# Earlier release of the output scatters, and a last tile finished in column halves

## The chip, the cores and the metric

One core of one Trainium2 chip runs the whole program. The metric is the time of the device in microseconds for one execution; a smaller one is better. The text uses the engines' short names: PE is the matrix engine (TensorE), DVE is VectorE, ACT is ScalarE, POOL is GpSimd, SP is the sync engine that issues loads. An engine has a sequencer, which waits on semaphores and issues, and the unit that does the work; "POOLq" is POOL's sequencer.

## The reference

128 images are cut into 196 patches each; with a class token that makes 197 tokens of 128 values. The tokens pass a linear state-space layer, and then a mixture of six experts, of which each token takes one. What this change touches is the end of the expert layer:

```python
xn = _layernorm(expert_in, gamma)                    # rows of one expert
hidden = gelu(einsum('ebcd,edh->ebch', xn, w1))      # 128 -> 512
expert_out = einsum('ebch,ehd->ebcd', hidden, w2)    # 512 -> 128
out = einsum('ebcd,bnec->bnd', expert_out, combine)  # times the token's gate
h = h + out                                          # the token's own row
```

So for every one of the 25,216 tokens: h + gate * (gelu(norm(h) @ w1) @ w2), written to the token's row of the output.

## The kernel before

The first part of the program (to about 490 us) makes the tokens and sorts their rows into one list per expert in device memory. The second part, with which this document deals, walks over those lists in 52 tiles (`NT`) of 512 rows, numbered 0 to 51. A tile is one expert's, or two half tiles of two experts (`paired`). Tiles 0 to 17 and 48 to 51 are written out, the others run in a loop of six.

Every engine has its own instruction stream, written by hand in the order in which it is to run; semaphores alone tie the streams together. A product is made of three matmuls, because operands are split into a high and a low part (high*high, low*high, high*low). For a tile k the work is:

- PE: rows turned (`turn`), then the first layer in four chunks c = 0..3 of 128 hidden values (`first_layer`, lines 685 to 688; 694 to 700 for paired tiles), each into its own PSUM bank (`ps_ht`, `ps_ut`, two of `ps_bu`; together `ps_g`).
- ACT: for every chunk a gelu that is rounded (line 905, the high part) and a gelu in full (line 906, in place in PSUM).
- DVE: the difference of the two is the low part (`low`, line 1460).
- PE: the second layer adds the four chunks into `ps_oo` or `ps_rank`; ACT copies the sum (`copy_y`, line 895, tile name `u_b`); PE turns it back (`back`, line 717, into `ps_rank`).
- DVE: `combine` casts the rows' places in the output to integers (line 1446) and then makes the result in four quarters of 128 rows, gate * y + h (line 1449, tile name `xm`).
- POOL: `store_tile` writes the four quarters with one indirect DMA each (line 1655), a scatter to the rows that the places name. Its sequencer waits for the places and for `combined` (the end of the fourth quarter), adds to a semaphore (line 1647), waits until an earlier tile's results have left, adds to another (line 1651) and issues the four scatters. Only for the last tile is each scatter released by its own quarter.

The streams are interleaved: PE turns tile k-1 back, and DVE combines it, in the middle of tile k. So DVE's step for tile k is: subtraction of chunk 0, the combining of tile k-1, subtractions of chunks 1, 2 and 3, with the preparation of later tiles in between. After tile 51 only its own turning back and combining are left. At the end SP waits until every scatter has landed.

Of the kernel before, what the change touches and what calls it, by code (L numbers as in the profile page):

```python
# [17 lines left out]
ALU = mybir.AluOpType  # L18
ACT = mybir.ActivationFunctionType
# [8 lines left out]
HID = 128  # L28
# [23 lines left out]
V = 6  # L52
# [36 lines left out]
def build(nc, x_main, x_tail, w_main, w_tail, w_tails, marks, cls, vecs, pos, b_ri, c_hp, c_ph, wg, w1, w2, consts, out):  # L89
    with ExitStack() as ctx:  # L90
# [193 lines left out]
        results_left, last_parts = sem("results_left"), sem("last_parts")  # L284

        block = ctx.enter_context(nc.Block())

# [57 lines left out]
        def slot(q, lag):  # L345
            return (q - lag) % U


        @block.sync
        def _(sp):  # L350
# [122 lines left out]
        def _(pe):  # L473
# [246 lines left out]
            def first_layer(k, v, chunks):  # L720
                w, w2nd = w_t[:, v % 3], w_t[:, 3]
                moving = (xn_t[:, 0, :], xn_t[:, 1, :])
                for c in chunks:
# [7 lines left out]
                                             True, True, xtl_ready, k + 1)  # L731
                    last.then_inc(up_ready, 1)

            def begin(k, v, g):

                pe.wait_ge(w_tile_landed[v], g * 16 + 16)
                if paired(k, v):
                    pe.wait_ge(pair_landed, pairs_upto(v, g) * 16)

                pe.wait_ge(xth_ready, k + 1)  # L740
                first_layer(k, v, [0, 1])

            def tile(k, v, g):
                fixed = isinstance(k, int)
                nv, ng = (v + 1) % V, g + (v + 1) // V
                if fixed and k == 1:
# [5 lines left out]
                first_layer(k, v, range(2, FC))  # L752
# [5 lines left out]
                wait(pe, yt_copied, k - 1)  # L758
                for c in range(FC):
# [12 lines left out]
                if not (fixed and k == NT - 1):  # L772
                    begin(k + 1, nv, ng)
# [2 lines left out]
                step(m, (m - 1) % U)  # L776
            close_first()
            for_tiles(pe, tile)
            back(NT - 1, (NT - 1) % V)


        @block.scalar
        def _(act):
# [113 lines left out]
            def tile(k, v, g):  # L897
                fixed = isinstance(k, int)
                if not (fixed and k == 0):
                    copy_y(k - 1, (v - 1) % V)  # L900
                for c in range(FC):
                    act.wait_ge(up_ready, k * FC + (c + 1))

                    wait(act, down_done, k * FC + (c + 1 - FC))
                    act.activation(hidden[:, 0, c, :], ps_g[c], ACT.Gelu).then_inc(high_done, 1)  # L905
                    act.activation(ps_g[c], ps_g[c], ACT.Gelu).then_inc(gelu_done, 1)  # L906
                if not (fixed and k == NT - 1):
                    turned_high(k + 1, (v + 1) % V)
# [6 lines left out]
            step(NQ + 2, (NQ + 1) % U)  # L915
            act.activation(warm[:], zeros[:, 0:1], ACT.Gelu)
            for_tiles(act, tile)
            copy_y(NT - 1, (NT - 1) % V)


        @block.vector
        def _(dve):
# [520 lines left out]
            def combine(k, v):  # L1443

                wait(dve, results_left, k + (1 - V))
                dve.tensor_copy(place_i[:, v, :], lt[:, v, :, HID + 3]).then_inc(placei_ready, 1)
                dve.wait_ge(y_ready, k + 1)
                for j in range(TJ):
                    one = dve.scalar_tensor_tensor(out=res[:, v, j, :], in0=ps_y[:, j * 128:(j + 1) * 128],  # L1449
                                                   scalar=lt[:, v, j, HID + 2:HID + 3], in1=lt[:, v, j, 0:HID],  # L1450
                                                   op0=ALU.mult, op1=ALU.add)
                    if isinstance(k, int) and k == NT - 1:
                        one.then_inc(last_parts, 1)
                    elif j == TJ - 1:
                        one.then_inc(combined, 1)

            def low(k, v, c):
                dve.wait_ge(gelu_done, k * FC + (c + 1))
# [3 lines left out]
            def tile(k, v, g):  # L1462
                fixed = isinstance(k, int)
                pv, nv, v2, g2 = (v - 1) % V, (v + 1) % V, (v + 2) % V, g + (v + 2) // V
                combines, follows, prepares = not (fixed and k == 0), not (fixed and k == NT - 1), not (fixed and k >= NT - 2)
                low(k, v, 0)
                if combines:
                    combine(k - 1, pv)
                if fixed and k == 0:
                    last_moments()  # L1470
                    last_top()
                low(k, v, 1)
                if fixed and k == 0:
                    last_choice()
                if fixed and k == 1:
                    last_shift()
                low(k, v, 2)
                if prepares:
# [243 lines left out]
```

## Time and profile before

| what | value |
|---|---|
| median of 3 runs | 829.17 us (828.3 to 829.68) |
| the profiled execution | 829.04 us, its span 827.2 us |
| busy share of PE, DVE, POOL, ACT | 98%, 82%, 71%, 57% |
| tiles of the expert layer | 52, one every 6.4 to 6.5 us |

The span goes from the first to the last instruction on the chip; 1.84 us of the execution lie outside it. PE is busy nearly all the time, but PE's last instruction ends at 817.25 us, and the span at 827.2 us. What lies behind is POOL's.

### The profile page before, as it was taken

To read this page: it belongs to the slowest core of one execution; us is meant where nothing else is said; L and a number is where in the kernel's file an instruction comes from. 1 tells how busy PE (TensorE), PEld (TensorE's weight loads), DVE (VectorE), ACT (ScalarE), POOL (GpSimd) and SP (SyncE) were. 2 spreads that over 40 slices of the span, in tenths; PEclk is the share of its full clock that TensorE was granted. 3 is DMA by queue.
4 is the path that set the end of the run, shared out by engine and by line. 5 is a ranking of instruction groups with operands and counts; after the bars stand their busy time and mean duration, and the time that the engine had idled before them with its cause. 6 is when DMAs were issued, how large, how long until landed. Compare 5 with 4: busy or idle time off the path is not lost.

```text
span 827.2 us, 21863 instructions
## 1 busy us (share of the span) xinstructions
PE 811.4 (98%) x6216; PEld 759.4 (92%) x6216; DVE 677.7 (82%) x3001; ACT 472.8 (57%) x1050; POOL 585.4 (71%) x739
## 2 busy tenths in 40 slices
PE   9999999999999999999999999999999999999994
PEld 8999999999999999999999878888888888888883
DVE  6788888888888888888788888878888888888783
ACT  3433443434433444434443478788887888877883
POOL 1367887878887888778877787777766665565665
PEclk9999999999999999999999999999999999999997
DMA  9554455454455445544451649778888888888860
GB/s 274 175 189 152 146 178 188 163 173 144 169 179 182 144 148 205 172 148 169 163 179 40 225 169 316 243 256 317 311 311 298 289 303 300 296 295 282 302 233 29
DMA packets 75597, 174.88 MB, mean 211 GB/s; under 512 B 11378, under 2 KB 50059, under 8 KB 61202
## 3 DMA queue, kind: packets, MB, share of 16 engines
q1 hardware_dynamic: 61438, 147.34, 51.2%
q0 software_dynamic: 12960, 26.26, 9.5%
q10 hardware_dynamic: 1140, 0.65, 0.3%
q8 instruction: 19, 0.31, 0.1%
q14 instruction: 40, 0.33, 0.1%
HBM read 77.91 MB, written 28.84 MB: 129 GB/s over the span
## 4 chain that ended last, share of the span: by engine, by line
PE 93%; DVE 3%; POOL 1%; issue 1%; ACT 1%; POOLq 0%; DVEq 0%; ACTq 0%
PE ps_h L528 20%; PE ps_oo L551 6%; PE ps_bu L612 5%; PE ps_h L529 5%; PE ps_oo L554 5%; PE ps_oo L553 5%; PE ps_oo L688 4%; PE ps_oo L685 4%; PE ps_oo L686 4%; PE ps_rank L717 3%; PE ps_h L708 3%; PE ps_bu L617 3%; PE ps_ut L587 2%; PE ps_bu L688 2%; PE ps_bu L685 2%; PE ps_bu L686 2%
## 5 line engine op out<-in xcount | busy, mean ns | idle before, releaser
L1655 POOL DMA_INDIRECT out<-xm,place_i x208 | 203.1, 976 | 110.1 <-issue 94.1
L1514 POOL DMA_INDIRECT lists<-rows,dest x197 | 197.4, 1002 | 55.1 <-issue 47.5
L821 ACT ACTIVATE u_b<-h_b,nmr,rs 128x128 f32<-128x128 f32 x197 | 81.3, 483 | 244.5 <-DVE nmr L1128 244.5
L528 PE MATMUL ps_h<-wm,xm 128*128 128x128 f32 x1568 | 207.9, 275 | 0.0
L528 PEld LDWEIGHTS ps_h<-wm,xm 128*128 128x128 f32 x1568 | 191.9, 192 | 0.0
L1498 POOL TENSOR_TENSOR rows<-ve,half_t 128x8 f32<-128x8 f32 (+1 forms) x50 | 82.1, 1642 | 4.2
L1460 DVE TENSOR_TENSOR hidden<-ps_ht,hidden 128x512 fp32r<-128x512 f32 x52 | 36.0, 692 | 55.9 <-ACT ps_ht L906 55.7
L529 PE MATMUL ps_h<-wt,xt 85*128 85x128 f32 x392 | 75.7, 274 | 0.0
L1460 DVE TENSOR_TENSOR hidden<-ps_bu,hidden 128x512 fp32r<-128x512 f32 x104 | 71.3, 686 | 1.2 <-ACT ps_bu L906 0.3
L905 ACT ACTIVATE hidden<-ps_bu 128x512 fp32r<-128x512 f32 x104 | 61.9, 595 | 9.3 <-PE ps_bu L688 6.3
L688 PE MATMUL ps_oo<-hidden,w_t 128*128 128x512 f32 x156 | 62.1, 398 | 0.6 <-DVE hidden L1460 0.6
L1107 DVE TENSOR_SCALAR h_b<-xm 128x128 f32<-128x128 f32 x200 | 62.6, 377 | 0.0
L685 PE MATMUL ps_oo<-hidden,w_t 128*128 128x512 f32 x156 | 61.7, 396 | 0.4 <-ACT hidden L905 0.4
L906 ACT ACTIVATE ps_bu<-ps_bu 128x512 f32<-128x512 f32 x104 | 62.1, 597 | 0.0
L686 PE MATMUL ps_oo<-hidden,w_t 128*128 128x512 f32 x156 | 61.6, 395 | 0.0
L1449 DVE SCALAR_TENSOR_TENSOR xm<-ps_rank,xm 128x128 f32<-128x128 f32 x208 | 58.2, 343 | 1.7 <-PE ps_rank L717 1.7
L529 PEld LDWEIGHTS ps_h<-wt,xt 85*128 85x128 f32 x392 | 59.5, 191 | 0.0
L612 PE MATMUL ps_bu<-hidden 128*128 128x256 f32 x392 | 58.6, 292 | 0.7 <-ACT hidden L840 0.7
L1498 POOL TENSOR_TENSOR ve<-mv,eps_t 128x4 f32<-128x4 f32 (+1 forms) x100 | 19.6, 196 | 54.6 <-DVE mv L1135 48.0
L895 ACT ACTIVATE u_b<-ps_oo 128x512 f32<-128x512 f32 x52 | 31.1, 598 | 44.3 <-PE ps_oo L688 33.7
L1498 POOL TENSOR_TENSOR rs<-ve,half_t 128x4 f32<-128x4 f32 (+1 forms) x50 | 51.3, 1026 | 3.9
L612 PEld LDWEIGHTS ps_bu<-hidden 128*128 128x128 f32 x392 | 49.5, 188 | 0.9 <-ACT hidden L840 0.9
(304 smaller groups left out, 2272.3 us busy)
## 6 DMA issues: line engine op xcount, KB each, us to landing
w_t<-w_all SPq DMA_DIRECT2D x65, 1024.0 KB, 4.9
xm<-x_main SPq DMA_DIRECT2D x47, 1024.0 KB
xm<-lists SPq DMA_DIRECT2D x39, 264.0 KB, 4.6
xt<-x_tail SPq DMA_DIRECT2D x49, 160.0 KB
xm<-lists SPq DMA_DIRECT2D x26, 132.0 KB
out<-xm,place_i POOLq DMA_INDIRECT x208
lists<-rows,dest POOLq DMA_INDIRECT x197, 3.8
raw<-w SPq DMA_DIRECT2D x12, 256.0 KB, 5.3
```

Source lines behind the costliest of these rows:

```text
L528: pe.matmul(ps_h[:, rows_t], xm[:, XSLOT[q], c, rows_t], wm[:, c, :], start=(c == 0), stop=False)
L529: last = pe.matmul(ps_h[:, rows_t], xt[:, XSLOT[q], rows_t], wt[:, XSLOT[q], :], start=False, stop=True)
L612: pe.matmul(ps_bu[:, c, 0:2 * B].rearrange("p (k b) -> p k b", k=2), bt[:, part, c, w, :], u[:, 0, 1 - w], start=(part == 0 and w == 0), s ...
L685: pe.matmul(out_ap, wh, xh, start=start, stop=False)
L686: pe.matmul(out_ap, wl, xh, start=False, stop=False)
L688: return pe.matmul(out_ap, wh, xl, start=False, stop=stop)
L821: last = act.activation(u_b[:, t, :], h_b[:, XSLOT[slot(q, 1)], t, :], ACT.Identity, bias=nmr1[:, t:t + 1], scale=rs1[:, t:t + 1])
L1107: last = dve.tensor_scalar(xn[:, j, :], lt[:, v, j, 0:HID], lt[:, v, j, HID:HID + 1], lt[:, v, j, HID + 1:HID + 2], ALU.mult, ALU.add)
L1460: dve.tensor_tensor(hidden[:, 1, c, :], ps_g[c], hidden[:, 0, c, :].bitcast(F32), ALU.subtract).then_inc(low_done, 1)
L1498: return pool.tensor_tensor(o, x, y, op)
L1514: pool.indirect_dma_start(out=lists, out_offset=bass.IndirectOffsetOnAxis(ap=dest[:, qs, t:t + 1], axis=0), in_=rows[:, qs, t, R_H:R_H + L ...
L1655: pool.indirect_dma_start(out=out, out_offset=bass.IndirectOffsetOnAxis(ap=place_i[:, v, j:j + 1], axis=0), in_=res[:, v, j, :], in_offset ...
```

## The change

Three things are altered. In every tile each of the four scatters is released by its own quarter: the first three quarters add to a semaphore `quartered`, the fourth to `combined`, and POOL waits for each just ahead of its scatter, with one addition to `pool_passed` in between. In the last tile's step on DVE, the combining of tile 50 stands ahead of the subtraction of chunk 0. And the last tile is finished by halves of its columns (256 rows of the tile each): the two halves of chunk 3 lie in two banks, their gelus and subtractions are made half by half, the second layer puts the two halves into two banks, the copy is made in two parts, and each quarter is turned back into a bank of its own and released by itself.

```diff
@@ PE
+            def down_by_halves(k, v):
+                w, w2nd = w_t[:, v % 3], w_t[:, 3]
+                sides = (slice(0, HALF), slice(HALF, TILE))
+                outs = (ps_yt[v % 2][:, sides[0]], ps_yt[(v + 1) % 2][:, sides[1]])
+                weights = (w, w2nd if paired(k, v) else w)
+                pe.wait_ge(yt_copied, k)
+                for c in range(FC):
+                    if c < FC - 1:
+                        pe.wait_ge(high_done, k * FC + (c + 1))
+                    for h in range(2):
+                        if c == FC - 1:
+                            pe.wait_ge(high_done, k * FC + (c + 1 + h))
+                        xh, xl = hidden[:, 0, c, sides[h]], hidden[:, 1, c, sides[h]]
+                        wh, wl = weights[h][:, 2, c, :], weights[h][:, 3, c, :]
+                        pe.matmul(outs[h], wh, xh, start=(c == 0), stop=False)
+                        pe.matmul(outs[h], wl, xh, start=False, stop=False)
+                        pe.wait_ge(low_done, k * FC + (c + 1 + (h if c == FC - 1 else 0)))
+                        last = pe.matmul(outs[h], wh, xl, start=False, stop=(c == FC - 1))
+                        if c == FC - 1 or h == 1:
+                            last.then_inc(down_done, 1)
+            def back_by_halves(k):
+                for h in range(2):
+                    pe.wait_ge(yt_copied, k + 1 + h)
+                    for j in (2 * h, 2 * h + 1):
+                        pe.transpose(ps_g[j][:, 0:128], y_t[:, j * 128:(j + 1) * 128], ident).then_inc(y_ready, 1)
...
-            back(NT - 1, (NT - 1) % V)
+            back_by_halves(NT - 1)
@@ ACT
+                    if fixed and k == NT - 1 and c == FC - 1:
+                        wait(act, down_done, k * FC + (c + 1 - FC))
+                        for h in range(2):
+                            act.wait_ge(up_ready, k * FC + (c + 1 + h))
+                            act.activation(hidden[:, 0, c, side_of(h)], last_up(h), ACT.Gelu).then_inc(high_done, 1)
+                            act.activation(last_up(h), last_up(h), ACT.Gelu).then_inc(gelu_done, 1)
+                        break
...
-            copy_y(NT - 1, (NT - 1) % V)
+            for h in range(2):
+                side = slice(h * HALF, (h + 1) * HALF)
+                act.wait_ge(down_done, NT * FC + h)
+                if h == 0:
+                    act.wait_ge(y_ready, NT - 1)
+                act.activation(y_t[:, side], ps_yt[(NT - 1 + h) % V % 2][:, side], ACT.Copy).then_inc(yt_copied, 1)
@@ DVE
-                    if isinstance(k, int) and k == NT - 1:
-                        one.then_inc(last_parts, 1)
-                    elif j == TJ - 1:
+                    if j == TJ - 1:
                         one.then_inc(combined, 1)
+                    else:
+                        one.then_inc(quartered, 1)
...
+                if fixed and k == NT - 1:
+                    combine(k - 1, pv)
                 low(k, v, 0)
-                if combines:
+                if combines and not (fixed and k == NT - 1):
                     combine(k - 1, pv)
...
-                low(k, v, 3)
+                if fixed and k == NT - 1:
+                    low_by_halves(k, v, FC - 1)
+                else:
+                    low(k, v, 3)
...
-            combine(NT - 1, (NT - 1) % V)
+            combine_quarters(NT - 1, (NT - 1) % V)
@@ POOL, store_tile
-                last = fixed and k == NT - 1
                 pool.wait_ge(placei_ready, k + 1)
-                if not last:
-                    pool.wait_ge(combined, k + 1)
                 pool.sem_inc(pool_passed, 1)
                 if not (fixed and k < 2):
 
                     pool.wait_ge(stored[(v - 2) % V], (g if v < 2 else g + 1) * (16 * TJ))
                     pool.sem_inc(results_left, 1)
                 for j in range(TJ):
-                    if last:
-                        pool.wait_ge(last_parts, j + 1)
+                    if j == TJ - 1:
+                        pool.wait_ge(combined, k + 1)
+                    else:
+                        pool.wait_ge(quartered, k * (TJ - 1) + (j + 1))
+                    pool.sem_inc(pool_passed, 1)
                     pool.indirect_dma_start(
```

The functions left out of the diff do the same split elsewhere: `up_by_halves` makes chunk 3 of tile 51's first layer in halves of 256 columns, `low_by_halves` subtracts them, `combine_quarters` waits for each turned quarter by itself.

How the instructions stand on DVE at the end of the program, before: the step of tile 51 (from the first subtraction into `hidden`) and what follows it.

```order
L1460 TENSOR_TENSOR hidden<-ps_ht,hidden 128x512 [waits gelu_done]
L1446 CAST place_i<-xm 128x4 [waits results_left]
L1449 SCALAR_TENSOR_TENSOR xm<-ps_rank,xm 128x128 [waits y_ready]
L1449 SCALAR_TENSOR_TENSOR xm<-ps_rank,xm 128x128 x3
L1460 TENSOR_TENSOR hidden<-ps_ut,hidden 128x512 [waits gelu_done]
L1460 TENSOR_TENSOR hidden<-ps_bu,hidden 128x512 [waits gelu_done] x2
L1446 CAST place_i<-xm 128x4 [waits results_left]
L1449 SCALAR_TENSOR_TENSOR xm<-ps_rank,xm 128x128 [waits y_ready]
L1449 SCALAR_TENSOR_TENSOR xm<-ps_rank,xm 128x128 x3
```

The same place now; line 1515 is the cast and 1518 the quarters of tile 50, 1550 and 1544 the subtractions, 1529 and 1532 the cast and quarters of tile 51:

```order
L1515 CAST place_i<-xm 128x4 [waits results_left]
L1518 SCALAR_TENSOR_TENSOR xm<-ps_rank,xm 128x128 [waits y_ready]
L1518 SCALAR_TENSOR_TENSOR xm<-ps_rank,xm 128x128 x3
L1550 TENSOR_TENSOR hidden<-ps_ht,hidden 128x512 [waits gelu_done]
L1550 TENSOR_TENSOR hidden<-ps_ut,hidden 128x512 [waits gelu_done]
L1550 TENSOR_TENSOR hidden<-ps_bu,hidden 128x512 [waits gelu_done]
L1544 TENSOR_TENSOR hidden<-ps_bu,hidden 128x256 [waits gelu_done]
L1544 TENSOR_TENSOR hidden<-ps_h,hidden 128x256 [waits gelu_done]
L1529 CAST place_i<-xm 128x4 [waits results_left]
L1532 SCALAR_TENSOR_TENSOR xm<-ps_ht,xm 128x128 [waits y_ready]
L1532 SCALAR_TENSOR_TENSOR xm<-ps_ut,xm 128x128 [waits y_ready]
L1532 SCALAR_TENSOR_TENSOR xm<-ps_bu,xm 128x128 [waits y_ready] x2
```

The cast and the four quarters of tile 50 have moved ahead of the subtraction of chunk 0, the last subtraction has become two of half the columns, and each quarter of tile 51 reads a bank of its own.

On POOL the scatters of tiles 48 to 51, the last instructions of the stream, stood before as:

```order
L1655 DMA out<-xm,place_i 25216x128 [waits placei_ready,combined,stored4]
L1655 DMA out<-xm,place_i 25216x128 x3
L1655 DMA out<-xm,place_i 25216x128 [waits placei_ready,combined,stored5]
L1655 DMA out<-xm,place_i 25216x128 x3
L1655 DMA out<-xm,place_i 25216x128 [waits placei_ready,combined,stored0]
L1655 DMA out<-xm,place_i 25216x128 x3
L1655 DMA out<-xm,place_i 25216x128 [waits placei_ready,stored1,last_parts]
L1655 DMA out<-xm,place_i 25216x128 [waits last_parts] x3
```

And now (line 1750 is the scatter), the last three of these tiles:

```order
L1750 DMA out<-xm,place_i 25216x128 [waits placei_ready,stored5,quartered]
L1750 DMA out<-xm,place_i 25216x128 [waits quartered] x2
L1750 DMA out<-xm,place_i 25216x128 [waits combined]
L1750 DMA out<-xm,place_i 25216x128 [waits placei_ready,stored0,quartered]
L1750 DMA out<-xm,place_i 25216x128 [waits quartered] x2
L1750 DMA out<-xm,place_i 25216x128 [waits combined]
L1750 DMA out<-xm,place_i 25216x128 [waits placei_ready,stored1,quartered]
L1750 DMA out<-xm,place_i 25216x128 [waits quartered] x2
L1750 DMA out<-xm,place_i 25216x128 [waits combined]
```

No scatter has moved; the first of each tile waits for the first quarter where it waited for the fourth, and the three behind it have waits of their own.

## Rows read from the trace of the kernel before

**Rows 1.** The page: instructions of one line as count | busy us, mean ns | idle.

```profile
PE 811.4 (98%) x6216; PEld 759.4 (92%) x6216; DVE 677.7 (82%) x3001; ACT 472.8 (57%) x1050; POOL 585.4 (71%) x739
...
L1449 DVE SCALAR_TENSOR_TENSOR xm<-ps_rank,xm 128x128 f32<-128x128 f32 x208 | 58.2, 343 | 1.7 <-PE ps_rank L717 1.7
```

**Rows 2.** The chain that ended last, its end: start us, us, what.

```profile
815.67 0.25 PE ps_oo L688
...
817.29 0.35 DVE xm L1449
...
823.54 0.97 POOL out L1655
```

**Rows 3.** Timeline of POOL: start us, us, instruction [idle before it <- what ended that].

```profile
801.70 1.04 POOL L1655 DMA_INDIRECT out<-xm,place_i  x1 [1.84 <-issue]
...
807.85 0.97 POOL L1655 DMA_INDIRECT out<-xm,place_i  x1 [1.28 <-DVE xm L1449]
...
814.60 0.97 POOL L1655 DMA_INDIRECT out<-xm,place_i  x1 [1.95 <-issue]
...
818.44 0.97 POOL L1655 DMA_INDIRECT out<-xm,place_i  x1 [0.30 <-DVE xm L1449]
819.71 0.97 POOL L1655 DMA_INDIRECT out<-xm,place_i  x1 [0.30 <-issue]
...
823.54 0.97 POOL L1655 DMA_INDIRECT out<-xm,place_i  x1 [0.30 <-issue]
```

**Rows 4.** Busy time by engine in the stretch behind the last scatter's start.

```profile
823.54:827.20 3.66, 0.00 (x0) 0.00 (x0) 0.00 (x0) 0.00 (x0) 0.97 (x1) 0.50 0.11 36
```

**Rows 5.** Timeline of DVE, columns as in rows 3.

```profile
801.56 0.33 DVE L1107 TENSOR_SCALAR h_b<-xm 128x128 f32<-128x128 f32 x1
...
805.77 1.12 DVE L1449 SCALAR_TENSOR_TENSOR xm<-ps_rank,xm 128x128 f32<-128x128 f32 x4
...
811.55 0.69 DVE L1460 TENSOR_TENSOR hidden<-ps_ht,hidden 128x512 fp32r<-128x512 f32 x1 [1.85 <-ACT ps_ht L906]
812.16 0.16 DVE L1446 CAST place_i<-xm 128x4 uint32<-128x4 f32 x1
812.23 1.12 DVE L1449 SCALAR_TENSOR_TENSOR xm<-ps_rank,xm 128x128 f32<-128x128 f32 x4
813.26 0.68 DVE L1460 TENSOR_TENSOR hidden<-ps_ut,hidden 128x512 fp32r<-128x512 f32 x1
813.86 1.39 DVE L1460 TENSOR_TENSOR hidden<-ps_bu,hidden 128x512 fp32r<-128x512 f32 x2
815.16 0.40 DVE L1446 CAST place_i<-xm 128x4 uint32<-128x4 f32 x1
817.29 1.13 DVE L1449 SCALAR_TENSOR_TENSOR xm<-ps_rank,xm 128x128 f32<-128x128 f32 x4 [1.72 <-PE ps_rank L717]
```

**Rows 6.** Lines 1647, 1651, 1655, four stretches: ns min/median/max, first and last start.

```profile
L1647 POOLq EVENT_SEMAPHORE  x1: 1037/1037/1037, 812.4 to 812.4; - x1
...
L1655 POOLq MOVE  x1: 29/29/29, 813.5 to 813.5; - x1
...
L1647 POOLq EVENT_SEMAPHORE  x1: 17/17/17, 816.0 to 816.0; - x1
...
L1655 POOL DMA_INDIRECT out<-xm,place_i x41: 969/972/1039, 759.9 to 823.5; - x41
```

**Rows 7.** Timeline of PE and ACT in tile 51's step.

```profile
810.92 0.60 PE L717 MATMUL ps_rank<-cst,u_b 128*128 128x128 f32 x4
...
813.91 0.61 ACT L906 ACTIVATE ps_bu<-ps_bu 128x512 f32<-128x512 f32 x1
...
815.94 0.60 ACT L895 ACTIVATE u_b<-ps_oo 128x512 f32<-128x512 f32 x1 [1.42 <-PE ps_oo L688]
...
816.59 0.66 PE L717 MATMUL ps_rank<-cst,u_b 128*128 128x128 f32 x4 [0.69 <-ACT u_b L895]
```

**Rows 8.** Lines with shapes kept apart: a DVE instruction of 256 columns from PSUM.

```profile
L949 DVE TENSOR_TENSOR rows<-ps_oo,h_b 128x256 f32<-128x256 f32 x98 | 40.8, 417 | 0.0
```

More of the change, by code:

```diff
@@ L283, in build @@
         stored = [sem(f"stored{v}") for v in range(V)]
[L284 removed]
+        results_left, quartered = sem("results_left"), sem("quartered")
         block = ctx.enter_context(nc.Block())
@@ L346, in slot, with side_of, last_up @@
             return (q - lag) % U
+        def side_of(h):
+            return slice(h * HALF, (h + 1) * HALF)
+        def last_up(h):
+            return (ps_g[FC - 1], ps_xt)[h][:, side_of(h)]
         @block.sync
@@ L732, in first_layer, with up_by_halves @@
                     last.then_inc(up_ready, 1)
+            def down_by_halves(k, v):
[23 more added lines that the diff above has]
+                        pe.transpose(ps_g[j][:, 0:128], y_t[:, j * 128:(j + 1) * 128], ident).then_inc(y_ready, 1)
+            def up_by_halves(k, v):
+                c = FC - 1
+                w, w2nd = w_t[:, v % 3], w_t[:, 3]
+                weights = (w, w2nd if paired(k, v) else w)
+                pe.wait_ge(low_done, k * FC + (c + 1 - FC))
+                pe.wait_ge(xtl_ready, k + 1)
+                for h in range(2):
+                    wh, wl = weights[h][:, 0, c, :], weights[h][:, 1, c, :]
+                    xh, xl = xn_t[:, 0, side_of(h)], xn_t[:, 1, side_of(h)]
+                    pe.matmul(last_up(h), wh, xh, start=True, stop=False)
+                    pe.matmul(last_up(h), wl, xh, start=False, stop=False)
+                    pe.matmul(last_up(h), wh, xl, start=False, stop=True).then_inc(up_ready, 1)
             def begin(k, v, g):
@@ L751, in tile @@
                     turn(k + 1, nv)
-                first_layer(k, v, range(2, FC))
+                if fixed and k == NT - 1:
+                    first_layer(k, v, [2])
+                    up_by_halves(k, v)
+                else:
+                    first_layer(k, v, range(2, FC))
                 if fixed and k == 0:
@@ L758, in tile @@
                 wait(pe, yt_copied, k - 1)
+                if fixed and k == NT - 1:
+                    down_by_halves(k, v)
+                    return
                 for c in range(FC):
@@ L917, in _ @@
             for_tiles(act, tile)
-            copy_y(NT - 1, (NT - 1) % V)
+            for h in range(2):
+                side = slice(h * HALF, (h + 1) * HALF)
[3 more added lines that the diff above has]
+                act.activation(y_t[:, side], ps_yt[(NT - 1 + h) % V % 2][:, side], ACT.Copy).then_inc(yt_copied, 1)
         @block.vector
@@ L1451, in combine, with combine_quarters, low_by_halves @@
                                                    op0=ALU.mult, op1=ALU.add)
-                    if isinstance(k, int) and k == NT - 1:
-                        one.then_inc(last_parts, 1)
-                    elif j == TJ - 1:
+                    if j == TJ - 1:
                         one.then_inc(combined, 1)
+                    else:
+                        one.then_inc(quartered, 1)
+            def combine_quarters(k, v):
+                wait(dve, results_left, k + (1 - V))
+                dve.tensor_copy(place_i[:, v, :], lt[:, v, :, HID + 3]).then_inc(placei_ready, 1)
+                for j in range(TJ):
+                    dve.wait_ge(y_ready, k + 1 + j)
+                    one = dve.scalar_tensor_tensor(out=res[:, v, j, :], in0=ps_g[j][:, 0:128],
+                                                   scalar=lt[:, v, j, HID + 2:HID + 3], in1=lt[:, v, j, 0:HID],
+                                                   op0=ALU.mult, op1=ALU.add)
+                    if j == TJ - 1:
+                        one.then_inc(combined, 1)
+                    else:
+                        one.then_inc(quartered, 1)
+            def low_by_halves(k, v, c):
+                for h in range(2):
+                    side = slice(h * HALF, (h + 1) * HALF)
+                    dve.wait_ge(gelu_done, k * FC + (c + 1 + h))
+                    dve.tensor_tensor(hidden[:, 1, c, side], last_up(h), hidden[:, 0, c, side].bitcast(F32),
+                                      ALU.subtract).then_inc(low_done, 1)
             def low(k, v, c):
@@ L1465, in tile @@
                 combines, follows, prepares = not (fixed and k == 0), not (fixed and k == NT - 1), not (fixed and k >= NT - 2)
+                if fixed and k == NT - 1:
+                    combine(k - 1, pv)
                 low(k, v, 0)
-                if combines:
+                if combines and not (fixed and k == NT - 1):
                     combine(k - 1, pv)
@@ L1479, in tile @@
                     normalise(k + 2, v2, g2, [0])
-                low(k, v, 3)
+                if fixed and k == NT - 1:
+                    low_by_halves(k, v, FC - 1)
+                else:
+                    low(k, v, 3)
                 if follows:
@@ L1652, in store_tile @@
                 for j in range(TJ):
-                    if last:
-                        pool.wait_ge(last_parts, j + 1)
+                    if j == TJ - 1:
+                        pool.wait_ge(combined, k + 1)
+                    else:
+                        pool.wait_ge(quartered, k * (TJ - 1) + (j + 1))
+                    pool.sem_inc(pool_passed, 1)
                     pool.indirect_dma_start(
```

## The prediction

> **What bounds the kernel now.** I read the page first, for the engines' shares: PE is busy for 98% of the span [rows 1]. A change that leaves PE's work alone in the tiles can save only where PE is not the bound, so next I looked at where the chain of waits ends. PE's last product of the second layer comes at 815.67, and from there the chain goes through the copy, the turning back and one combining, and then stays on POOL's scatters to the last one at 823.54 [rows 2]. The reader is to see that PE has finished (816.59 + 0.66 = 817.25 [rows 7]) ten microseconds ahead of the end of the span at 827.20 [rows 4].
>
> POOL's timeline tells why. The first scatter of tile 50 starts at 814.60, the first of tile 51 at 819.71, the last of all at 823.54 [rows 3]. That is eight scatters on end: (823.54 - 814.60) / 7 = 1.277 us from one to the next, 0.97 of it busy and 0.30 idle, and the same over the border of the two tiles (818.44 to 819.71 is 1.27). Tile 51's first quarter is released early enough: its combining begins at 817.29 [rows 5], a quarter takes 0.35 [rows 2], and at 817.64 the unit still has tile 50's fourth, at 818.44, ahead of it. So the end is not set by tile 51 but by the moment at which tile 50's *first* scatter starts: end of span = that start + 8.94 (seven steps) + 3.66 (from the last start to the end [rows 4]). As long as the eight stay unbroken, what that start gains, the program gains.
>
> That start waits for the whole combining of tile 50, which ends at 812.23 + 1.12 = 813.35 [rows 5], 1.25 ahead of 814.60. The combining in turn stands behind the subtraction of chunk 0, which DVE took at 811.55 although PE had turned tile 50 back by 810.92 + 0.60 = 811.52 [rows 5, 7].
>
> **The change part by part.**
>
> *Tile 50 combined ahead of the first subtraction.* DVE is idle for 1.85 ahead of 811.55 [rows 5], so the cast (0.16 alone) falls into that idle time. The first quarter can begin 0.04 behind PE's turning (817.25 to 817.29 in tile 51 [rows 5, 7]), at 811.56 where it began at 812.23: 0.67 earlier.
>
> *Release by quarter.* Its end is 811.56 + 0.35 = 811.91; the wait so far ended with the fourth quarter. Against 813.35 the release comes 1.44 earlier.
>
> *From release to start.* Tile 50 shows 1.25 for this, tile 49 shows 807.85 - (805.77 + 1.12) = 0.96 [rows 3, 5]. The sequencer's rows show what lies in it: its wait ends at 812.4 + 1.04, and the first step of the scatter's issue comes at 813.5 [rows 6], with the second addition (line 1651) between them. In the new order that addition and its wait stand ahead of the release, and only the addition that does the waiting remains; I estimate 0.1 saved from those two times. So 1.15 or 0.86. The idle time ahead of a tile's first scatter is of the same two kinds: tiles 48 and 50 (801.70, 814.60) have 1.84 and 1.95 that no semaphore in the profile ends, tile 49 has 1.28 ended by DVE [rows 3]. I take tile 50's own value, 1.15. First start: 811.91 + 1.15 = 813.06, that is 1.54 earlier than 814.60; with the shorter one 812.77, or 1.83. With nothing saved by the order of the additions it is 1.44.
>
> *Is the unit free then?* Tile 49's first quarter ends at 805.77 + 0.35 = 806.12; its first scatter starts by 807.27 at the latest and the fourth 3.83 later, at 811.10; that one has ended at 812.07, and another could start 0.30 later, at 812.37. It is free.
>
> *The added waits and additions.* Each scatter has now a wait and an addition ahead of it on POOL's sequencer. Behind a wait stand all later scatters and nothing else; who waits for them are later tiles' results, and at the end SP. Two additions of tile 51 were made at 816.0, in the middle of a running scatter and with others still to come [rows 6], and the border with these two additions costs the same 1.27 as the other gaps [rows 3]; four scatters of the last tile had waits of their own already and kept 1.277. Lower bound: nothing. Upper bound: the whole event-to-issue step of 0.1 on each of the eight, 0.8. I take nothing. In the tiles before, POOL needs 4 x 1.277 = 5.1 of the 6.4 to 6.5 of a tile, so even 0.1 for each stays hidden there, and PE keeps the pace; earlier scatters in those tiles gain nothing.
>
> *Tile 51 by halves.* If the eight start at 813.06, tile 51's first scatter is due at 813.06 + 4 x 1.277 = 818.17, and its quarter has to be ready by 818.17 - 1.15 = 817.02 (or 817.31 with 0.86). In the old order it would be ready at 817.64 and break the chain by 0.33 to 0.62. So the halves are needed. DVE: behind the combining the subtractions begin at 811.56 + 1.03 (812.23 to 813.26 [rows 5]) = 812.59 and follow each other by 0.60; the third ends at about 814.5, the half ones, at 0.417 for 256 columns [rows 8], at about 814.8 and 815.2. Unhalved the last ended at 813.86 + 1.39 = 815.25 [rows 5], so moving the combining ahead makes the last one no later; the first one, 1.04 later, costs PE about 0.1 at its third matmul of chunk 0, where it had 0.1 at chunk 1. PE: the first half of the sum is ready three half matmuls ahead of its end; a whole one takes 0.25 [rows 2], so 0.35 ahead of 815.91: 815.56 to 815.65. ACT's gelus are no limit, the last ended at 814.52 [rows 7]. Half a copy takes between 0.3 and the 0.60 of a whole one [rows 7], PE then 0.05 and a third of a microsecond for the first turning, DVE 0.04 + 0.35: ready at 816.6 to 817.0. That is within 817.02, by little at the upper bound. The second half follows 0.4 behind, and its quarters are due only 2.55 later. Cost or gain beyond that: nothing, as POOL hides it.
>
> The sum: 829.04 - 0.67 - 0.77 - 0.10 = 827.50 for the profiled execution, which stands 0.13 under the median of 829.17; against the median 827.63, or -0.19%.
>
> One rule speaks against early release. 801.70 is the longest of 41 scatters, 1.039 against a median of 0.972 [rows 3, 6], and DVE's preparation at 801.56 runs over its start; the cast at 815.16 took 0.40 where the one at 812.16 took 0.16, and ended at 815.56 as the scatter begun at 814.60 ended [rows 3, 5]. The Trainium skill, "SBUF — State Buffer", section "Who interferes with whom", says that DVE in its two-port modes and GpSimd lock each other out of a shared pair of ports for a whole instruction. The trace agrees that something holds one up for the other; a scatter loses 0.07 at most there. By the rule a scatter could be held for a whole 0.33 of a preparation, but beside the scatters of tiles 50 and 51 no preparation is left.
>
> **The rivals.**
>
> *The shorter wait for tile 50.* If the long value belongs to the code's layout and not to the tile, the new instructions may bring 0.86: 829.17 - 1.83 = 827.34. For it: the same line shows both values. Against: tiles 48 and 50 are of one kind, and tile 50's value is the long one.
>
> *Tile 51's first quarter late.* If the halves bring less than 0.35, the eight break at the border and the gain is that of an unhalved end: 1.54 - 0.33 = 1.21, 827.96. For it: 0.02 of room at the bounds taken together. Against: the middle of my values leaves 0.2 or more.
>
> *Scatters held up by DVE.* Eight at 0.07 each would take 0.54: 828.17. Against: in the stretch of tiles 50 and 51 DVE does subtractions and combinings from PSUM, beside which the present scatters keep 0.97.
>
> *Slower: the additions put the scatters in line.* Should an addition wait for the scatter ahead of it to end, each step would be 0.97 and then 0.86 from issue to start, 1.83 instead of 1.277: seven steps lose 3.9, and with 1.54 gained the end comes 2.3 later, 831.5; in the tiles 4 x 1.83 = 7.3 exceeds 6.4 to 6.5 and POOL would become the bound, which costs more still. It decides from 0.22 for each of the seven steps. Against it stand the additions made in the middle of a running scatter.
>
> *The change does nothing.* If POOL had another reason to start tile 50 at 814.60 (its wait for tile 48's landing), it stays 829.2. Tile 48's scatters lie eight microseconds back, so I give it little.
>
> **How the numbers follow.** Forecast 0.52, shorter wait 0.20, late quarter 0.12, held up 0.08, in line 0.04, nothing 0.04. About 0.2% (1.66 us) is what a measurement of this kernel can tell from no change: below 827.51 is faster. The forecast lies 0.12 above that border and the runs of one kernel differ by 0.7 about their median, so I count a little under half of it as faster, with nearly all of the shorter wait: 0.43. Slower, 0.05: the additions in line, and chance. The rest, 0.52, is no change that can be told. The range runs from 826.9 (the shorter wait, with 0.45 for the runs' spread) to 828.5 (held up, with 0.35).
>
> **What would show it.** Tile 50's first scatter at 813.0 to 813.1, counted from an unchanged end of PE's turning at 811.52; eight scatters 1.277 apart; tile 51's first combining ended before 817.0; the last scatter's start 3.66 ahead of the end; PE's pace in the tiles unchanged. A gap over 0.30 between the eight would make the prediction wrong, and so would a first start that is not 1.15 behind its quarter.

## The result, and the profile after

The changed kernel takes 827.68 us (median of 13 runs, 826.55 to 827.93) against 829.25 us for the kernel before, timed beside it (median of 13): 1.57 us less, ratio 0.998 with a 95% interval of 0.9973 to 0.9988, which does not reach 1. The forecast was 827.6 us, 0.19% less. The profiled execution took 827.68 us too, with a span of 825.9.

POOL's timeline of the changed kernel, the last two scatters of tile 49 and the eight of tiles 50 and 51 (start us, us, instruction [idle before it <- what ended that]); line 1750 is the scatter:

```profile
809.73 0.97 POOL L1750 DMA_INDIRECT out<-xm,place_i  x1 [0.30 <-issue]
811.00 0.97 POOL L1750 DMA_INDIRECT out<-xm,place_i  x1 [0.30 <-issue]
813.25 0.97 POOL L1750 DMA_INDIRECT out<-xm,place_i  x1 [1.27 <-DVE xm L1518]
814.52 0.98 POOL L1750 DMA_INDIRECT out<-xm,place_i  x1 [0.31 <-issue]
815.81 0.97 POOL L1750 DMA_INDIRECT out<-xm,place_i  x1 [0.30 <-DVE place_i L1529]
817.09 0.97 POOL L1750 DMA_INDIRECT out<-xm,place_i  x1 [0.30 <-issue]
818.36 0.97 POOL L1750 DMA_INDIRECT out<-xm,place_i  x1 [0.30 <-issue]
819.64 0.97 POOL L1750 DMA_INDIRECT out<-xm,place_i  x1 [0.30 <-issue]
820.91 0.97 POOL L1750 DMA_INDIRECT out<-xm,place_i  x1 [0.30 <-issue]
822.19 0.97 POOL L1750 DMA_INDIRECT out<-xm,place_i  x1 [0.30 <-issue]
```

The eight scatters still stand on end, (822.19 - 813.25) / 7 = 1.277 from one to the next as in [rows 3], and no idle time over 0.31 lies between those eight. What has moved is the first one.

PE and DVE around it, from the changed kernel's timelines of the two engines ("..." stands for rows left out); line 724 turns tile 50 back, 1518 combines it, 1550 and 1544 are the subtractions, 1529 and 1532 tile 51's cast and quarters:

```profile
809.78 0.16 DVE L1515 CAST place_i<-xm 128x4 uint32<-128x4 f32 x1
...
811.09 0.60 PE L724 MATMUL ps_rank<-cst,u_b 128*128 128x128 f32 x4
811.73 1.13 DVE L1518 SCALAR_TENSOR_TENSOR xm<-ps_rank,xm 128x128 f32<-128x128 f32 x4 [1.78 <-PE ps_rank L724]
812.77 0.68 DVE L1550 TENSOR_TENSOR hidden<-ps_ht,hidden 128x512 fp32r<-128x512 f32 x1
...
814.56 0.41 DVE L1544 TENSOR_TENSOR hidden<-ps_bu,hidden 128x256 fp32r<-128x256 f32 x1
814.89 0.41 DVE L1544 TENSOR_TENSOR hidden<-ps_h,hidden 128x256 fp32r<-128x256 f32 x1
815.23 0.27 DVE L1529 CAST place_i<-xm 128x4 uint32<-128x4 f32 x1
816.79 0.35 DVE L1532 SCALAR_TENSOR_TENSOR xm<-ps_ht,xm 128x128 f32<-128x128 f32 x1 [1.29 <-PE ps_ht L768]
```

Against [rows 5, 7] the combining of tile 50 begins 0.04 behind the end of PE's turning (811.69), where it began 0.71 behind. Two executions differ in the 810 us ahead of this place, here by 0.17 (811.69 against 811.52), and the profiled ones of this study by up to 1.9. So times of the end are best counted from the end of PE's turning of tile 50, which is the last point that the change does not touch: from there the first of the eight starts 3.08 behind in the kernel before and 1.56 behind now, the last one 12.02 and 10.50. The end of the span follows 3.67 later in both. That is 1.52 us less at the end, and 1.36 less span, because this execution came to the turning 0.17 later.

In the tiles nothing has changed pace. ACT's copies of the second layer's sums, of the kernel before (52 tiles) and of the changed one (without the last tile, whose two half copies stand on another line); ns min/median/max, first and last start:

```profile
L895 ACT ACTIVATE u_b<-ps_oo x52: 597/598/601, 485.5 to 815.9; 128x512 f32<-128x512 f32 x52
```

```profile
L952 ACT ACTIVATE u_b<-ps_oo x51: 597/598/602, 485.6 to 809.9; 128x512 f32<-128x512 f32 x51
```

Tile 50's copy started at 809.74 in the kernel before, and at 809.91 now (its row before and the second view's last start):

```profile
809.74 0.60 ACT L895 ACTIVATE u_b<-ps_oo 128x512 f32<-128x512 f32 x1 [0.84 <-PE ps_oo L700]
```

That is 50 tiles in 324.3 us in both, 6.49 each.

### The profile page after: what moved, and what is told of

It is laid out like the page before. It is cut to its first block, busy times and chain, and to the rows that moved or that the text cites. A ratio compares the mean times of both kernels' runs of the same rounds, so it can differ in the third digit from the quotient of the medians.

```text
span 825.9 us, 22195 instructions
## 1 busy us (share of the span) xinstructions
PE 811.7 (98%) x6231; PEld 760.4 (92%) x6231; DVE 678.0 (82%) x3002; ACT 473.1 (57%) x1053; POOL 585.0 (71%) x739
## 4 chain that ended last, share of the span: by engine, by line
PE 93%; DVE 3%; issue 1%; POOL 1%; ACT 1%; POOLq 0%; ACTq 0%
PE ps_h L535 20%; PE ps_oo L558 6%; PE ps_bu L619 5%; PE ps_h L536 5%; PE ps_oo L561 5%; PE ps_oo L560 5%; PE ps_oo L695 4%; PE ps_oo L692 4%; PE ps_oo L693 4%; PE ps_rank L724 3%; PE ps_h L715 3%; PE ps_bu L624 3%; PE ps_ut L594 2%; PE ps_bu L695 2%; PE ps_bu L692 2%; PE ps_bu L693 2%
## 5 line engine op out<-in xcount | busy, mean ns | idle before, releaser
L695 PE MATMUL ps_oo<-hidden,w_t 128*128 128x512 f32 x152 | 60.4, 398 | 0.7 <-DVE hidden L1550 0.7
L692 PE MATMUL ps_oo<-hidden,w_t 128*128 128x512 f32 x152 | 60.2, 396 | 0.4 <-ACT hidden L969 0.4
L693 PE MATMUL ps_oo<-hidden,w_t 128*128 128x512 f32 x152 | 60.1, 395 | 0.0
```

The source lines that it names most:

```text
L692: pe.matmul(out_ap, wh, xh, start=start, stop=False)
L693: pe.matmul(out_ap, wl, xh, start=False, stop=False)
L695: return pe.matmul(out_ap, wh, xl, start=False, stop=stop)
```

## The experiments

Each edit is shown against the changed kernel, except where the text says otherwise. "Behind the turning" counts from the end of PE's turning of tile 50, in the run's own profile.

**The release by quarter alone.**

```diff
-                if fixed and k == NT - 1:
-                    combine(k - 1, pv)
                 low(k, v, 0)
-                if combines and not (fixed and k == NT - 1):
+                if combines:
                     combine(k - 1, pv)
...
-            back_by_halves(NT - 1)
+            back(NT - 1, (NT - 1) % V)
...
```

> Only the release by quarter in all tiles; combining order and last tile as before. Theory (the end is the start of tile 50's first scatter plus eight unbroken steps): the first scatter of tile 50 starts 0.71 + 0.35 + 1.17 = 2.23 us behind the end of PE's turning of tile 50, where it was 3.08 before and 1.56 in the changed kernel. Tile 51's first scatter is due 7.34 behind that point and ready at 6.98 to 7.29, so the eight stay unbroken: 0.85 us less than before, ratio 0.9990. Rival (the halving of the last tile makes the gain): no change from before. Rival (earlier scatters help in all tiles): more than 0.85, and a tile pace below 6.4 to 6.5.

Measured: 828.54 us against 829.36, ratio 0.9991 (0.9982 to 1.0). The times alone could not tell 0.85 from nothing. The profile can:

```profile
810.84 0.60 PE L724 MATMUL ps_rank<-cst,u_b 128*128 128x128 f32 x4
812.14 1.12 DVE L1506 SCALAR_TENSOR_TENSOR xm<-ps_rank,xm 128x128 f32<-128x128 f32 x4
813.66 0.97 POOL L1733 DMA_INDIRECT out<-xm,place_i  x1 [1.92 <-DVE xm L1506]
...
822.62 0.97 POOL L1733 DMA_INDIRECT out<-xm,place_i  x1 [0.30 <-issue]
```

The first scatter starts 813.66 - 811.44 = 2.22 behind the turning (2.23 expected), the last one 11.18, eight on end: 0.84 less than before, without any halving. The first rival falls. So does the second: tiles 0 to 50 pass at 6.49 each, as before.

**The order alone.** Against the kernel before:

```diff
+                if fixed and k == NT - 1:
+                    combine(k - 1, pv)
                 low(k, v, 0)
-                if combines:
+                if combines and not (fixed and k == NT - 1):
                     combine(k - 1, pv)
```

> Only tile 50's combining put ahead of the last tile's first subtraction; scatters released as before. Theory: release at 0.04 + 1.12 = 1.16 behind PE's turning, start 1.25 later at 2.41 instead of 3.08, the eight unbroken: 0.67 us less than before, ratio 0.9992. Rival (the halving makes the gain): no change. Rival (delayed subtractions cost PE time that reaches the end): nothing gained, as tile 51's first quarter comes late.

Measured: 828.69 against 829.36, ratio 0.999 (0.9981 to 0.9999).

```profile
811.21 0.60 PE L717 MATMUL ps_rank<-cst,u_b 128*128 128x128 f32 x4
...
814.23 0.97 POOL L1657 DMA_INDIRECT out<-xm,place_i  x1 [1.28 <-issue]
```

The first scatter starts 814.23 - 811.81 = 2.42 behind the turning (2.41 expected), the last one 11.38, unbroken: 0.64 less. The two rivals fall. Tile 51's first quarter is combined 6.15 behind the turning, where the kernel before had 6.12; so the subtractions that stand back for the combining cost 0.03 there, as long as the tile is whole.

**The halves alone.**

```diff
-                if fixed and k == NT - 1:
-                    combine(k - 1, pv)
                 low(k, v, 0)
-                if combines and not (fixed and k == NT - 1):
+                if combines:
                     combine(k - 1, pv)
...
+                last = fixed and k == NT - 1
                 pool.wait_ge(placei_ready, k + 1)
+                if not last:
+                    pool.wait_ge(combined, k + 1)
...
```

> Only the last tile by halves; order of the combining and release of tiles 0 to 50 as before. Theory: tile 51 is not what the end waits for, its first scatter stands behind tile 50's four; tile 51's first quarter is combined about 0.5 us earlier and its scatter starts no earlier: no change, ratio 1.000, last scatter 12.0 us behind PE's turning of tile 50. Rival (tile 51's own path sets the end): 0.5 us less, ratio 0.9994.

Measured: 829.41 against 829.36, ratio 1.0002 (0.9993 to 1.0011).

```profile
811.44 0.60 PE L724 MATMUL ps_rank<-cst,u_b 128*128 128x128 f32 x4
...
815.11 0.97 POOL L1751 DMA_INDIRECT out<-xm,place_i  x1 [1.94 <-issue]
...
817.10 0.35 DVE L1532 SCALAR_TENSOR_TENSOR xm<-ps_ht,xm 128x128 f32<-128x128 f32 x1 [1.02 <-PE ps_ht L768]
```

Tile 50's first scatter starts 3.07 behind the turning (3.08 before). Tile 51's first quarter is ready 5.41 behind it, 0.71 earlier than before, and the last scatter starts 12.01 behind, as before. Here an earlier result behind a full queue is worth nothing.

**Without the halves.**

```diff
-                    first_layer(k, v, [2])
-                    up_by_halves(k, v)
+                    first_layer(k, v, range(2, FC))
...
-            back_by_halves(NT - 1)
+            back(NT - 1, (NT - 1) % V)
...
-            combine_quarters(NT - 1, (NT - 1) % V)
+            combine(NT - 1, (NT - 1) % V)
```

> The changed kernel without the halves: quarters released in all tiles and tile 50 combined first, last tile whole. Theory: tile 50's first scatter starts 1.56 us behind PE's turning, as in the changed kernel; tile 51's first is then due 6.67 behind it, but its quarter is ready only at 6.1 and the scatter at 6.98 to 7.29: a gap of 0.6 to 0.9 instead of 0.30 between tile 50's last scatter and tile 51's first, and 0.3 to 0.6 us more than the changed kernel, that is 0.9 to 1.2 less than before (ratio 0.9986 to 0.9989). Rival (the halves bring nothing, POOL hides them anyway): the same as the changed kernel, ratio 0.998.

Measured: 827.73 against 829.36, ratio 0.9982 (0.9973 to 0.9991); by time alone not to be told from the changed kernel. PE's turning of tile 50, the first three quarters of tile 51's combining on DVE (the view ends ahead of the fourth), and on POOL tile 50's last scatter and tile 51's first two:

```profile
812.04 0.60 PE L724 MATMUL ps_rank<-cst,u_b 128*128 128x128 f32 x4
...
818.44 0.87 DVE L1506 SCALAR_TENSOR_TENSOR xm<-ps_rank,xm 128x128 f32<-128x128 f32 x3 [1.99 <-PE ps_rank L724]
...
818.04 0.97 POOL L1735 DMA_INDIRECT out<-xm,place_i  x1 [0.30 <-issue]
819.67 0.97 POOL L1735 DMA_INDIRECT out<-xm,place_i  x1 [0.65 <-DVE xm L1506]
820.94 0.97 POOL L1735 DMA_INDIRECT out<-xm,place_i  x1 [0.30 <-issue]
```

The idle time of 0.65 ahead of 819.67, ended by DVE's first quarter, is the break that was expected (0.6 to 0.9); all others are 0.30 or 0.31. The last scatter starts 10.86 behind the turning, 0.36 later than in the changed kernel. The halves are worth 0.36, and only together with the two other parts.

**Release by quarter in the last two tiles alone.**

```diff
+                late = fixed and k >= NT - 2
+                if not late:
+                    pool.wait_ge(combined, k + 1)
+                    pool.sem_inc(pool_passed, 1)
                 for j in range(TJ):
-                    if j == TJ - 1:
+                    if not late:
+                        pass
+                    elif j == TJ - 1:
```

> The changed kernel, with the release by quarter kept for tiles 50 and 51 alone; tiles 0 to 49 wait for the whole combining. Theory: in the tiles before, PE keeps the pace and POOL has time to spare; tile 50's first scatter still starts 1.56 us behind PE's turning, the last one 10.50 behind it: the time of the changed kernel, ratio 0.998 to before. Rival (earlier scatters help in all tiles): between before and the changed kernel, with a slower pace in the tiles.

Measured: 827.74 against 829.32, ratio 0.9983 (0.9974 to 0.9992); first scatter 1.56, last 10.50 behind the turning, both as in the changed kernel. Neither time nor trace shows that the change is worth anything in tiles 0 to 49.

**Without the additions, in tiles 48 to 51.**

```diff
-                    pool.sem_inc(pool_passed, 1)
+                    if not (fixed and k >= NT - 4):
+                        pool.sem_inc(pool_passed, 1)
```

> The changed kernel, without the addition to a semaphore ahead of each scatter in tiles 48 to 51. Theory (an addition costs a step of 0.08 us ahead of the issue of tile 50's first scatter and is hidden at the other seven): the first start comes 1.48 behind PE's turning instead of 1.56, steps stay at 1.28, the last one 10.42 behind. Rival (the additions cost something at every scatter): steps shorter than 1.28. If the long step of 0.84 in the issue of tile 50's first scatter (0.55 at others) comes from the place of the code, it may become short here, with a start at 1.19.

Measured: 827.19 against 829.32, ratio 0.9975 (0.9965 to 0.9986).

```profile
810.99 0.60 PE L724 MATMUL ps_rank<-cst,u_b 128*128 128x128 f32 x4
...
813.06 0.97 POOL L1751 DMA_INDIRECT out<-xm,place_i  x1 [1.29 <-DVE xm L1518]
```

The first scatter starts 1.48 behind the turning, steps are 1.27 to 1.29, the last one starts 10.42 behind. One addition costs 0.08, and that once. The long issue step stayed: 1.09 from the quarter's end to the first scatter, against 1.17 with the addition.

**Three additions.**

```diff
-                    pool.sem_inc(pool_passed, 1)
+                    for _ in range(3):
+                        pool.sem_inc(pool_passed, 1)
```

> The changed kernel, with three additions ahead of each scatter instead of one, in all tiles. Theory: two more steps of 0.08 us ahead of tile 50's first scatter (start 1.72 instead of 1.56 behind PE's turning), the other seven stay at 1.28, as POOL's sequencer runs ahead of the unit: 0.16 us more than the changed kernel, the pace of the tiles unchanged. Rival (additions put the scatters in line): each step longer by 0.16 or more, 1.3 us more than the changed kernel at the end, and more in the tiles.

Measured: 827.58 against 829.32, ratio 0.9983 (0.9973 to 0.9992); first scatter 1.71 behind the turning (1.72 expected), the seven steps 1.27 to 1.29, the last one 10.65. So the rival of scatters put in line is refuted by dose as well as by absence: 0, 1 and 3 additions give 10.42, 10.50 and 10.65.

**One scatter more, in tile 10.** The long step itself, which the prediction took from tile 50's own row without a reason, was tried next.

```diff
+                    if fixed and k == 10:
+                        pool.indirect_dma_start(
+                            out=out, out_offset=bass.IndirectOffsetOnAxis(ap=place_i[:, (v - 2) % V, 3:4], axis=0),
+                            in_=res[:, (v - 2) % V, 3, :], in_offset=None,
+                            bounds_check=NTOK - 1, oob_is_err=False).then_inc(again, 16)
+                        pool.wait_ge(again, 16)
                     pool.sem_inc(results_left, 1)
```

> The changed kernel, with one scatter issued twice in tile 10 (a quarter of tile 8 is written again with the same values, and landed before its buffer is released), far ahead of the end. It asks what makes tile 50's first scatter start 1.17 us behind its quarter where tile 49's starts 0.88 behind. Theory A (every eighth scatter on the queue has the long issue step, 0.84 instead of 0.55): the count is shifted by one, the long step falls on another scatter where others stand queued and hide it, and tile 50's first starts 1.27 behind PE's turning, the last one 10.21 to 10.5, for tile 51's first quarter then becomes the later of the two: 0.05 to 0.3 us less than the changed kernel. Theory B (the place of the code, or tile 50 itself): unchanged, 1.56 and 10.50.

Measured: 827.21 against 829.32, ratio 0.9978 (0.9969 to 0.9987). Tiles 50 and 51 on POOL:

```profile
812.62 0.98 POOL L1757 DMA_INDIRECT out<-xm,place_i  x1 [0.69 <-DVE xm L1519]
...
816.45 0.97 POOL L1757 DMA_INDIRECT out<-xm,place_i  x1 [0.30 <-issue]
817.98 0.97 POOL L1757 DMA_INDIRECT out<-xm,place_i  x1 [0.55 <-issue]
```

Tile 50's first starts 1.26 behind the turning, 0.88 behind its quarter: it does not belong to tile 50. But the long step is now at tile 51's first, and breaks the eight there by 0.25; the last one starts 10.44 behind the turning. So an edit 250 us earlier changed which tile has it, and neither theory as stated had put it there. Theory A's numbers came out (1.27, and 10.21 to 10.5), but not its mechanism: counted by eight, the long step would now stand at a fourth scatter, behind others.

**Two scatters more, with one wait and with two.** On the kernel without additions; the second edit differs from the first by a wait for each.

```diff
+                        pool.indirect_dma_start(
...
+                            in_=res[:, (v - 2) % V, 2, :], in_offset=None,
...
+                        pool.indirect_dma_start(
...
+                            in_=res[:, (v - 2) % V, 3, :], in_offset=None,
...
+                        pool.wait_ge(again, 32)
```

> The kernel without additions in tiles 48 to 51, with two scatters issued again in tile 10 and one wait for both. One more scatter with one wait moved the long issue step from tile 50's first scatter to tile 51's first. Theory A (it goes by the count of scatters): with two more it falls inside a tile, where others stand queued; tile 50's first starts 1.19 us behind PE's turning, tile 51's first follows unbroken or nearly, the last one 10.12 behind: 0.38 less than the changed kernel. Theory B (it changes over with each time that POOL has gone idle and waited): one wait more, as with one scatter: tile 50's first at 1.19, tile 51's first at 6.54, the last one 10.37. Theory C (tile 50 itself): 1.48 and 10.42.

> As the kernel with two scatters issued again and one wait, but each of the two is waited for by itself. Theory A (count of scatters): the same as with one wait, last scatter 10.12 us behind PE's turning. Theory B (each idle wait changes it over): two changes cancel, tile 50's first is long again, 1.48, and the last one 10.42. Theory C (place of the code): either may stand here, and nothing ties it to the other run.

Measured: 827.31 against 829.17, ratio 0.9979 (0.997 to 0.9989), and 827.17 against 829.17, ratio 0.9974 (0.9963 to 0.9984). Both are alike: tile 50's first 1.18 behind the turning, tile 51's first 6.54 and 6.53, the last one 10.36. That is not the count of scatters (no break was expected then). The first of the two is what theory B gave, to 0.01, but the second is not, as two waits were to cancel; so it is not the count of waits either. Why the first scatter of every other tile is issued in 0.84 and that of the others in 0.55 stays open. The place of the code, which every one of these edits moves, is neither shown nor excluded; but the runs with none and with three additions move it too, and in them the long step stayed at tile 50's first.

By their traces these two are the shortest from the turning to the end: 10.36 and 3.50 or 3.51 to the span's end, 13.86 and 13.87, against 10.50 + 3.67 = 14.17 in the changed kernel and 15.69 before. The times can't tell them from the changed kernel.

## Why the prediction was right

*Where the end is set.* Right. The first four runs, with one or two of the three parts each, put the last scatter at 12.01, 11.38, 11.18 and 10.86 behind the turning, and each is the start of tile 50's first scatter, plus 8.94 to 8.96 for seven steps, plus a break where one was due. Its sign of being wrong, a gap over 0.30, is met by one idle time of 0.31 in the letter alone: the steps run from 1.27 to 1.29 in both kernels.

*The two parts of the gain, 0.67 and 0.77.* The order moved the start by 0.66 (3.08 to 2.42), the release by 0.86 (3.08 to 2.22; forecast 0.77, and 0.10 for the saved second addition). Together 1.52 where 1.54 was forecast, and parts and sum agree, as they lie one behind the other on one path.

*From release to start.* 1.17 for the long kind, 1.15 forecast. The value was right for a reason that was only a guess, and to that extent by luck: the scatter of tile 50 kept the long step in all kernels but those with scatters added in tile 10. In those it became short, and the last scatter still came only 0.06 earlier, because the long step had gone over to tile 51's first scatter and broken the eight there. The rival of the shorter wait priced a short step at 1.83 - 1.54 = 0.29, as if all else stayed as it is. With one scatter added the end of the span came 0.23 earlier, counted from the turning (13.94 against 14.17), but 0.17 of that lies behind the last scatter's start, where the rival had nothing.

*The additions at nothing.* Right: with none, one and three ahead of each scatter the seven steps are 1.27 to 1.29. The one that counts stands ahead of tile 50's first scatter, costs 0.08, and was held in the 1.15 already. What was mis-sized a little is the second addition that is saved: 0.10 was put down, and 1.25 became 1.17.

*Tile 51 by halves.* Ready at 816.79 + 0.35 = 817.14, 5.45 behind the turning; forecast were 816.6 to 817.0, 5.1 to 5.5 behind it. Inside, at the late end. The step that was mis-sized is PE's stall behind the moved subtraction: "about 0.1" was put down, and it was 0.35. PE and ACT in the changed kernel, second layer of tile 51, from chunk 0 to the end (line 759 is the matmul that needs the low part, 987 the copy in two halves):

```profile
813.05 0.28 PE L757 MATMUL ps_oo<-hidden,w_t 128*128 128x256 f32 x1
813.51 0.39 PE L759 MATMUL ps_oo<-hidden,w_t 128*128 128x256 f32 x1 [0.18 <-DVE hidden L1550]
...
815.67 0.28 PE L759 MATMUL ps_oo<-hidden,w_t 128*128 128x256 f32 x1
...
815.99 0.72 ACT L987 ACTIVATE u_b<-ps_oo 128x256 f32<-128x256 f32 x2 [1.14 <-PE ps_oo L759]
...
816.01 0.28 PE L759 MATMUL ps_oo<-hidden,w_t 128*128 128x256 f32 x1
```

Steps are 0.11 to 0.12, and here 0.46 lies between two starts. With the order alone, where the matmuls are whole, the forecast of 0.1 holds (line 688 is the one that needs the low part):

```profile
813.27 0.40 PE L686 MATMUL ps_oo<-hidden,w_t 128*128 128x512 f32 x1
813.62 0.50 PE L688 MATMUL ps_oo<-hidden,w_t 128*128 128x512 f32 x1
```

There 0.35 lies between two starts whose usual step is 0.23. So the two parts act on each other, which the prediction left out: two half matmuls take 0.23 where two whole ones take 0.47, PE comes to the low part 0.23 sooner, and waits that much longer. In the changed kernel the first half of the sum ends at 815.95 and ACT takes it at 815.99; the two half copies took 0.72 together. The delay reached tile 51's first quarter and stopped there: its scatter could have started at 817.14 + 0.88 = 818.02 and did start at 818.36, behind tile 50's fourth. The price of the late quarter, 0.33 to 0.62, was right too: 0.36 without the halves.

*Scatters held up by DVE.* They were not: beside the subtractions all eight took 0.97 or 0.98. DVE was held up instead, and not always. The cast at 815.23 began 0.71 into a scatter, took 0.27 and ended at 815.50 with it (814.52 + 0.98); the one at 809.78 began 0.05 into a scatter and took its usual 0.16. The Trainium skill, "SBUF — State Buffer", section "Who interferes with whom", has DVE in its two-port modes, which a cast can enter, and GpSimd lock each other out, the second waiting for the whole instruction of the first; the trace agrees for the one cast and not for the other. All twelve traces together say where the line runs: the 136 casts of places that began 0.06 to 0.52 into a scatter took 0.16, and the 106 that began 0.52 to 0.80 into one ended with it, to 0.01. So here only the second half of a scatter held a cast up, and the loser was the engine with time to spare.

*The pace in the tiles.* Unchanged, as said, and shown by the run with the release in the last two tiles alone.

*The chances.* The prediction took 0.2% as the least that can be told and gave 0.52 to a change that stays below it. The measured 827.68 does lie above its border of 827.51, but the interval of 0.9973 to 0.9988 tells it from no change: the border was set wider than the runs needed.

## What to carry to other kernels

Where one engine drains a queue at the end, find the first entry of the last unbroken stretch: what lets that one start sets the end, and work on later entries is worth nothing until the stretch breaks. When the first entry has been moved, work out at once when the next one must be ready; here a half-made last tile was worth nothing alone and 0.36 us beside the other parts. For effects of a tenth of a per cent, count from the last event that the change leaves alone, within each profile: with 8 to 13 runs the intervals here are 1.2 to 1.7 us wide, while the first scatter's start behind the turning came out as 1.56 in all three profiles in which it was due there.

## What the runs showed of the hardware

A scatter of 128 rows of 512 bytes took POOL 0.97 us and 0.30 idle, whether or not waits and up to three semaphore additions stood ahead of it; from the end of the DVE instruction that releases it to its start, with POOL idle, 0.88 or 1.17 with one addition between. The two values come from one step of its issue, 0.55 or 0.84, which alternated from tile to tile and changed over when scatters were added 250 us earlier. In the three kernels in which tile 51's first scatter had the long step, the end of the span came 3.50 or 3.51 behind the last scatter's start instead of 3.67; why was not tried. It is not the landing: in all twelve kernels SP's waits for the scatters are over 2.45 to 2.46 behind that start. What comes last is POOL's own closing DRAIN; in the kernel before (ns min/median/max, first and last start; "q" is an engine's sequencer):

```profile
L90 POOLq DRAIN  x1: 7130/7130/7130, 819.9 to 819.9; - x1
L90 SPq COMPARE_BRANCH  x1: 38/38/38, 826.0 to 826.0; - x1
```

It ends at 819.9 + 7.13 = 827.0, 1.0 behind SP's waits, and the span follows 0.2 later. In the three kernels it ends 0.17 sooner.
